# Graph layer with a sort by node: part sizes 16, 64 and 20 batches, counting of the second part moved between the placings of the first, and a shorter sequence for the tables

## Chip, cores and metric

One core of one Trainium2 chip. The metric is the device time of the program in microseconds; for the kernel before it is the median of three runs.

## What is computed

A graph layer on 3125 nodes and 103125 edges of 32 features. Each edge belongs to the node `src`. For each node the edges' features are summed, their maximum and their mean taken; a two-layer perceptron follows, then residual and normalisation.

```python
row = edge_index[0]                                   # = src, 103125 entries, in no order
seg_sum = jax.ops.segment_sum(edge_attr, row, num_segments=N)
seg_max = jax.ops.segment_max(edge_attr, row, num_segments=N)
cnt = jax.ops.segment_sum(jnp.ones((edge_attr.shape[0], 1), edge_attr.dtype), row, num_segments=N)
seg_mean = seg_sum / jnp.maximum(cnt, 1.0)
seg_max = jnp.where(cnt > 0, seg_max, 0.0)
h = jnp.concatenate([seg_sum, seg_max, seg_mean, u[batch]], axis=1)
h = jax.nn.relu(h @ W1 + b1)
x = _layernorm(x + h @ W2 + b2, axis=-1)
```

## The kernel before, in words

The kernel sorts the edges by node and then scans them. The edges lie as 806 tiles of 128; 8 tiles are a batch, 10 batches a group, and 100 batches with a rest of 6 tiles are all of them. They are sorted in three parts, `PARTS = [2, 6, 2]` in groups (20, 60 and 20 batches). For each part:

- **Count** (`count_batch`). A node number is split into a high and a low digit (95 x 33). DVE writes one-hots of both digits into a ring of two buffers, `hot_c`; in the first part it writes the high ones alone, while POOL (`offsets_lo`, L425) and ACT (`square_lo` L538, `hot_lo` L545) make the low ones. PE multiplies them into a histogram in `misc_p` (L653).
- **Table** (L952 to L963). DVE copies the histogram to `hist`, scans it to `incl`, splits the row totals into two bf16 halves `tot1` and `tot2`; PE turns these into offsets with two matmuls (L720, L721), and DVE writes `ends` and `starts`.
- **Place** (`place_batch` on DVE, `match_batch` and `turn_batch` on PE, `rank_batch` and `copy_batch` on ACT). For each batch DVE writes the one-hots anew (`hot_batch`, ring `hot`). PE counts each tile's steps (L664) and transposes the one-hots (L670); ACT copies both out of PSUM (L513, L518). PE matches every edge of a tile with the others (L681, L682), and ACT sums that to ranks (L529). DVE scans the steps to running starts (L855) and splits these in two bf16 parts (L859, L861), PE looks each edge's entry up (L689, L690), and DVE picks and adds (L865, L868, L873) to the place of each edge in the sorted array.
- **Scatter** (POOL, L438). One indirect DMA for each tile writes its 128 edges to their places in `sorted_s` in DRAM. `rows` and `place` are rings of ten batches: DVE's place of batch b waits for batch b - 10 to have landed.
- **Heads, scan, carry, mend.** DVE and PE mark where nodes begin, DVE scans the sorted rows in chunks of up to 134 columns (L1086, L1088), with 32 sums and 32 maxima a chunk, and POOL fetches each node's last entry (L478).

The order is written out by hand in two lists. `PLAN` is read by PE, ACT and DVE and says between which batches of placing (pairs in `("place", a, b)`) counts, heads, scans and so on stand; `POOL_PLAN` does the same for POOL. SP loads the rows of the edges, one group ahead, and the sorted chunks, all in one queue, in order. Each engine works through its own instructions in order and waits on semaphores: PE's count waits for `c_hot`, DVE's next one-hot in the ring of two for `c_used`, POOL for `place_ready`.

In the kernel before, the second part's 60 batches are counted in one block behind batch 19's place, after the constants that the later stages need (`late_constants`) and the split of the other keys (`split_keys`). The first part's table is read by ACT's DMA too, but nothing on the way to the first scatter waits for that.

Of the kernel before, what the change touches and what calls it, by code (L numbers as in the profile page):

```python
# [23 lines left out]
BF16 = mybir.dt.bfloat16  # L24
# [29 lines left out]
PARTS = [2, 6, 2]  # L54
# [11 lines left out]

FIRST_GROUP = [sum(PARTS[:s]) for s in range(NP_ + 1)]
M = [PARTS[s] * GT + (RT if s == NP_ - 1 else 0) for s in range(NP_)]
CHUNKS = []
for _m in M:  # L70
# [19 lines left out]
PLAN = [("count", 0), ("place", 0, 10), ("count", 1), ("load", 0), ("place", 10, 13), ("heads", 0), ("place", 13, 15),  # L90
        ("scan", 0, 0), ("place", 15, 17), ("scan", 0, 1), ("carry", 0), ("place", 17, 20),
# [9 lines left out]
POOL_PLAN = [("scatter", 0, 2), ("scatter", 2, 4), ("mend", 0), ("scatter", 4, 6), ("scatter", 6, 8), ("scatter", 8, 10),  # L101
             ("rest",), ("mend", 1), ("fetch", 0, 0, 1), ("landed",), ("fetch", 0, 1, NODE_J), ("fetch", 1, 0, EARLY_J),
             ("mend", 2), ("fetch", 1, EARLY_J, NODE_J), ("fetch", 2, 0, NODE_J)]
# [9 lines left out]
def gnn_kernel(nc, x, src, edges, u, w1, b1, w2, b2, out):  # L113
# [8 lines left out]
    with ExitStack() as ctx:  # L122
# [21 lines left out]
        above = sb("above", [P, P], BF16)  # L144
# [14 lines left out]
        tot1 = sb("tot1", [P, 1], BF16)  # L159
        tot2 = sb("tot2", [P, 1], BF16)  # L160
# [70 lines left out]
        ht = xs[:, :, :, :].rearrange("p a b c -> p (a b c)")[:, 2 * COLS:4 * COLS].rearrange("p (a b) -> p a b", a=2)  # L231
        y = rs[0:NODE_P, 0, 0:NODE_J, :]
# [86 lines left out]
        def batches(s):  # L319

            return FIRST_GROUP[s] * GB, FIRST_GROUP[s + 1] * GB, s == NP_ - 1

# [17 lines left out]
        def _(sp):  # L340
# [46 lines left out]
            for s in range(NP_):  # L387
                g0, g1 = FIRST_GROUP[s], FIRST_GROUP[s + 1]
# [26 lines left out]
        def _(pool):  # L415
# [31 lines left out]
            def scatter_group(s, g, at_start=False):  # L447
                for k in range(GB):
                    b = g * GB + k
                    pool.wait_ge(place_ready, b + 1)  # L450
# [32 lines left out]
            for step in POOL_PLAN:  # L483
                if step[0] == "scatter":
                    part = max(s for s in range(NP_) if FIRST_GROUP[s] <= step[1])
                    if step[1] == 0:
                        scatter_group(part, 0, at_start=True)
                    if step[2] > 1:
                        with pool.Fori(max(step[1], 1), step[2]) as g:
                            scatter_group(part, g)  # L490
# [16 lines left out]
        def _(act):  # L507
# [45 lines left out]
            square_lo(1, 1)  # L553
            hot_lo(0, 0)
            square_lo(2, 0)
            hot_lo(1, 1)
            with act.Fori(1, a_end // 2 - 1) as q:
                square_lo(q * 2 + 1, 1)
                hot_lo(q * 2, 0)
                square_lo(q * 2 + 2, 0)  # L560
                hot_lo(q * 2 + 1, 1)
            square_lo(a_end - 1, 1)
            hot_lo(a_end - 2, 0)
            hot_lo(a_end - 1, 1)
# [80 lines left out]
        def _(pe):  # L645
            def count_batch(a, par, nt, first, final, s):
# [4 lines left out]
                one_hot = hot if isinstance(a, int) and a == 0 else hot_c  # L651
                for t in range(nt):
                    ins = nc.tensor.matmul(misc_p[0:HI, 0:LO], one_hot[:, par, t, 0:HI], one_hot[:, par, t, HI:P],  # L653
                                           start=first and t == 0, stop=final and t == nt - 1)
                ins.then_inc(c_used, 1)

            def turn_batch(b, par, nt=BT):

                if not (isinstance(b, int) and b < 1):
                    pe.wait_ge(hot_ready, b)  # L660
                    pe.wait_ge(steps_ready, b)
                by_tile = steps_p[0:HI, 0:LO * BT].rearrange("p (l t) -> p l t", t=BT)
                for t in range(nt):
                    ins = nc.tensor.matmul(by_tile[:, :, t], hot[:, par, t, 0:HI], hot[:, par, t, HI:P],  # L664
# [4 lines left out]
                for t in range(nt):  # L669
                    ins = nc.tensor.transpose(hot_tp[:, t * P:(t + 1) * P], hot[:, par, t, :], ident_b[:, :])  # L670
                ins.then_inc(hot_tr, 1)

            def match_batch(b, par, nt=BT):

                pe.wait_ge(hot_t_ready, b + 1)
                for h in range(2):
# [6 lines left out]
                    ins.then_inc(match_ready, 1)  # L683
                pe.wait_ge(parts_ready, b + 1)
# [9 lines left out]
            for step in PLAN:  # L694
                if step[0] == "count":
# [3 lines left out]
                    if s >= 1:  # L699
# [3 lines left out]
                    count_batch(a0, 0, BT, True, False, s)  # L703
                    count_batch(a0 + 1, 1, BT, False, False, s)
                    if not short:
                        a1 -= 2
                    with pe.Fori(a0 + 2, a1, 2) as a:
                        count_batch(a, 0, BT, False, False, s)
                        count_batch(a + 1, 1, BT, False, False, s)
                    if short:  # L710
                        count_batch(a1, 0, RT, False, True, s)
                    else:
# [7 lines left out]
                    nc.tensor.matmul(misc_p[0:HI, 64:65], above[0:HI, 0:HI], tot1[0:HI, :], start=True, stop=False)  # L720
                    nc.tensor.matmul(misc_p[0:HI, 64:65], above[0:HI, 0:HI], tot2[0:HI, :],  # L721
# [494 lines left out]
```

## Time and profile before

| | us |
|---|---|
| median of 3 runs (lowest, highest) | 1180.85 (1180.33, 1181.16) |
| profiled execution, its own time | 1178.61 |
| its span | 1176.8 |
| busy in it: PE, DVE, ACT, POOL | 586.0, 768.6, 390.5, 877.8 |
| POOL's 806 scatters, busy | 789.1 |
| granted TensorE clock, mean | 0.559 of full |

PE, DVE, ACT and POOL are TensorE, VectorE, ScalarE and GpSimd. "Busy" counts the time in which an engine executes; POOL's span for an indirect DMA is the time in which it makes the descriptors, and between two of them stands a short "issue" time in which it waits for nothing that the profile shows. In a timeline, the brackets say how long the engine was idle before a row and which work released it. DVE often waits for POOL in this trace, where the ring of places is full.

### The profile page before, as it was taken

The page shows a single profiled execution, that of the slowest core. Times are in us where ns is not written, and L with a number is a line of the kernel's source. Part 1 is how long each engine was busy: PE and PEld are TensorE (multiplying, and loading weights), DVE is VectorE, ACT ScalarE, POOL GpSimd, SP SyncE. Part 2 cuts the span into 40 slices and gives each one's busy share as a digit, 9 for nine tenths or more (in the row PEclk, how much of TensorE's full clock was granted, in tenths as well). Part 3 has the DMA queues.
Part 4 walks back from the last instruction along what each step waited for, and adds up shares of the span by engine and source line. Part 5 has one row for each costly group of instructions (what it writes and reads, how often), then busy time and mean ns, then how long its engine had stood idle before and what let it go on. Part 6 is the DMA issues. An engine that isn't in the chain of part 4 may idle for free.

```text
span 1176.8 us, 20277 instructions
## 1 busy us (share of the span) xinstructions
PE 586.0 (50%) x5866; PEld 504.7 (43%) x5869; DVE 768.6 (65%) x2019; ACT 390.5 (33%) x1891; POOL 877.8 (75%) x913
## 2 busy tenths in 40 slices
PE   6877566665427774444436746544413321600036
PEld 5776455655326764333435716533412221500014
DVE  8778599877897754444339757533349999743913
ACT  6666400243326663333320605433302221400003
POOL 4677777777777777777777777777777777777774
PEclk9987555555565555555555555555555555555559
DMA  2001101030321101011010101101045544003511
GB/s 89 13 13 35 35 13 35 15 124 14 125 72 66 35 13 38 13 35 35 13 35 15 35 13 35 36 13 35 14 169 214 234 165 155 17 12 115 211 28 46
DMA packets 37709, 71.47 MB, mean 61 GB/s; under 512 B 17319, under 2 KB 31552, under 8 KB 35746
## 3 DMA queue, kind: packets, MB, share of 16 engines
q1 hardware_dynamic: 6370, 28.50, 7.2%
q0 software_dynamic: 28288, 15.81, 5.7%
q10 hardware_dynamic: 3008, 26.67, 5.6%
q8 instruction: 16, 0.26, 0.1%
q14 instruction: 27, 0.22, 0.1%
HBM read 30.33 MB, written 40.59 MB: 60 GB/s over the span
## 4 chain that ended last, share of the span: by engine, by line
POOL 66%; issue 24%; DVE 5%; PE 1%; POOLq 1%; DMA 1%; DVEq 1%; ACT 0%
POOL sorted L438 60%; POOL got L478 4%; DVE hot_c L823 3%; POOL feat L478 2%; DVE hot_c L827 1%; PE misc_p L653 1%; DMA sorted<-rows,place 1%; DVEq L940 0%; POOL mended L469 0%; DMA got<-scanned,at_n 0%; DVEq L827 0%; POOLq L450 0%; POOLq L453 0%; POOLq L445 0%; POOLq L444 0%
## 5 line engine op out<-in xcount | busy, mean ns | idle before, releaser
L438 POOL DMA_INDIRECT sorted<-rows,place x806 | 789.1, 979 | 257.1 <-issue 243.9
L529 ACT ACTIVATE rank_of<-match 128x128 bf16<-128x128 f32 x806 | 209.6, 291 | 417.0 <-PE match L682 233.6
L681 PE MATMUL match<-hot_t 128*128 128x128 bf16 x806 | 173.5, 304 | 112.6 <-ACT hot_t L518 112.6
L689 PE MATMUL entry_p<-part,hot_t 95*128 95x33 bf16 x806 | 112.7, 242 | 218.0 <-DVE part L861 218.0
L689 PEld LDWEIGHTS entry_p<-part,hot_t 95*128 95x128 bf16 x806 | 98.4, 126 | 229.2 <-DVE part L861 228.8
L529 ACT ACTIVATION_READ_ACCUMULATOR rank_of<-match 128x1 f32 x806 | 180.0, 223 | 0.0
L682 PE MATMUL match<-before,ident_b 128*128 128x128 bf16 x806 | 176.0, 307 | 0.0
L681 PEld LDWEIGHTS match<-hot_t 128*128 128x128 bf16 x806 | 113.1, 142 | 136.1 <-issue 129.3
L873 DVE TENSOR_TENSOR place<-base,rank 128x8 f32 (+2 forms) x101 | 17.4, 172 | 198.7 <-POOLq L445 157.0
L518 ACT COPY hot_t<-hot_tp 128x1024 bf16<-128x1024 bf16 (+1 forms) x101 | 102.0, 1010 | 46.1 <-PE hot_tp L670 45.8
L682 PEld LDWEIGHTS match<-before,ident_b 128*128 128x128 bf16 x806 | 115.9, 144 | 0.8 <-issue 0.6
L690 PE MATMUL entry_p<-part,hot_t 95*128 95x33 bf16 x806 | 112.9, 242 | 0.0
L653 PE MATMUL misc_p<-hot_c 128*95 128x33 bf16 x798 | 82.5, 248 | 51.1 <-DVE hot_c L827 47.9
L670 PE MATMUL hot_tp<-ident_b,hot 128*128 128x128 bf16 x806 | 103.5, 308 | 0.0
L690 PEld LDWEIGHTS entry_p<-part,hot_t 95*128 95x128 bf16 x806 | 100.3, 128 | 0.0
L653 PEld LDWEIGHTS misc_p<-hot_c 128*95 128x95 bf16 x798 | 71.4, 189 | 62.6 <-DVE hot_c L827 37.6
L513 ACT COPY steps<-steps_p 95x264 f32<-95x264 f32 (+1 forms) x101 | 38.0, 377 | 173.4 <-PE steps_p L664 173.0
L823 DVE TENSOR_TENSOR hot_c<-const_p,hi_b 128x760 bf16<-128x760 f32 x100 | 93.2, 938 | 3.2 <-PE misc_p L653 2.3
L823 DVE TENSOR_TENSOR hot<-const_p,hi_b 128x760 bf16<-128x760 f32 (+1 forms) x101 | 94.8, 939 | 0.0
L670 PEld LDWEIGHTS hot_tp<-ident_b,hot 128*128 128x128 bf16 x806 | 84.9, 149 | 0.0
L664 PE MATMUL steps_p<-hot 128*95 128x33 bf16 x806 | 83.6, 271 | 1.1
L855 DVE TENSOR_TENSOR_SCAN runs<-const_p,steps 95x297 f32<-95x297 f32 x101 | 78.0, 772 | 3.5
(172 smaller groups left out, 865.3 us busy)
## 6 DMA issues: line engine op xcount, KB each, us to landing
scanned<-rs ACTq DMA_DIRECT2D x4, 3840.0 KB
sorted<-rows,place POOLq DMA_INDIRECT x806
rows<-in_edge_attr SPq DMA_DIRECT2D x20, 640.0 KB
xs<-sorted SPq DMA_DIRECT2D x4, 1920.0 KB, 15.2
scanned<-rs ACTq DMA_DIRECT2D x2, 2560.0 KB
scanned<-rs ACTq DMA_DIRECT2D x1, 4288.0 KB
xs<-sorted SPq DMA_DIRECT2D x2, 1280.0 KB, 9.0
xs<-sorted SPq DMA_DIRECT2D x1, 2144.0 KB, 8.3
```

The costliest lines, as they stand in the source:

```text
L438: pool.indirect_dma_start(out=sorted_d[s], out_offset=bass.IndirectOffsetOnAxis(ap=place[0:n, slot, t:t + 1], axis=0), in_=rows[0:n, slot, ...
L518: nc.scalar.copy(hot_t[:, par, 0:nt, :].rearrange("p a b -> p (a b)"), hot_tp[:, 0:nt * P]).then_inc(hot_t_ready, 1)
L529: ins = nc.scalar.activation(rank_of[:, par, t, :], match[h][:, (t % (BT // 2)) * P:(t % (BT // 2) + 1) * P], ACT.Relu, accum_out=rank[:, ...
L653: ins = nc.tensor.matmul(misc_p[0:HI, 0:LO], one_hot[:, par, t, 0:HI], one_hot[:, par, t, HI:P], start=first and t == 0, stop=final and t ...
L664: ins = nc.tensor.matmul(by_tile[:, :, t], hot[:, par, t, 0:HI], hot[:, par, t, HI:P], start=True, stop=True)
L670: ins = nc.tensor.transpose(hot_tp[:, t * P:(t + 1) * P], hot[:, par, t, :], ident_b[:, :])
L681: nc.tensor.matmul(o, hot_t[:, par, t, :], hot_t[:, par, t, :], start=True, stop=False)
L682: ins = nc.tensor.matmul(o, ident_b[:, :], before[:, :], start=False, stop=True)
L689: nc.tensor.matmul(o, hot_t[0:HI, par, t, :], part1[0:HI, par, :, t], start=True, stop=False)
L690: ins = nc.tensor.matmul(o, hot_t[0:HI, par, t, :], part2[0:HI, par, :, t], start=False, stop=True)
L823: ins = v.tensor_tensor(dst[:, 0:nt, 0:HI], ramp_p.unsqueeze(1).to_broadcast([P, nt, HI]), hi_b[:, bass.ds(c, nt)].unsqueeze(2).to_broadca ...
L855: v.tensor_tensor_scan(flat(runs), keep_p[0:HI, :], flat(steps), 0.0, ALU.mult, ALU.add).then_inc(dve_step, 1)
```

## The change

The parts are now 16, 64 and 20 batches. The first part's 16 batches of one-hots are written into a place of their own each, `kept`, which lies in the scan's output buffer `rs` (not yet used then); steps, transposes and `picked` of batches 0 to 15 read them there, so `hot_batch` is left out for batches 1 to 15. The second part's 64 batches are counted inside the placing of batches 1 to 15, four or five in each (`AHEAD`), with `late_constants` and the second split behind batch 0's place. The table takes the totals as fp32 and one matmul, and writes `starts` in one operation. The loops of these stretches are written out as straight code on PE, DVE and ACT, and on POOL in group 1, in which the first part ends.

```diff
-PARTS = [2, 6, 2]
+PARTS = [16, 64, 20]
...
+FIRST = [sum(PARTS[:s]) for s in range(NP_ + 1)]
+KEPT = FIRST[1]
+AHEAD = [FIRST[1] + (FIRST[2] - FIRST[1]) * max(b - 1, 0) // (KEPT - 1) for b in range(KEPT + 1)]
+LATE = 2
+M = [PARTS[s] * BT + (RT if s == NP_ - 1 else 0) for s in range(NP_)]
...
-PLAN = [("count", 0), ("place", 0, 10), ("count", 1), ("load", 0), ("place", 10, 13), ("heads", 0), ("place", 13, 15),
-        ("scan", 0, 0), ("place", 15, 17), ("scan", 0, 1), ("carry", 0), ("place", 17, 20),
+PLAN = [("count", 0), ("place", 0, 8), ("count", 1), ("load", 0), ("place", 8, 12), ("heads", 0), ("place", 12, 15),
+        ("scan", 0, 0), ("place", 15, 16), ("carry", 0), ("place", 16, 20),
...
-POOL_PLAN = [("scatter", 0, 2), ("scatter", 2, 4), ("mend", 0), ("scatter", 4, 6), ("scatter", 6, 8), ("scatter", 8, 10),
+POOL_PLAN = [("scatter", 0, 1), ("scatter", 1, 2), ("scatter", 2, 4), ("mend", 0), ("scatter", 4, 6), ("scatter", 6, 8),
+             ("scatter", 8, 10), ("rest",), ("mend", 1), ("fetch", 0, 0, 1), ("landed",), ("fetch", 0, 1, NODE_J),
...
-        above = sb("above", [P, P], BF16)
+        above = sb("above", [P, P])
...
+        kept = rs[:, :, :, :].rearrange("p a b c -> p (a b c)").bitcast(BF16)[:, 0:KEPT * BT * P].rearrange(
+            "p (b t e) -> p b t e", b=KEPT, t=BT)
+
+        def hot_of(b, par):
+            return kept[:, b, :, :] if isinstance(b, int) and b < KEPT else hot[:, par, :, :]
...
             for s in range(NP_):
-                g0, g1 = FIRST_GROUP[s], FIRST_GROUP[s + 1]
+                g0, g1 = FIRST[s] // GB, FIRST[s + 1] // GB
...
             def hot_lo(a, par):
                 act.wait_ge(lo_sq_ready, a + 1)
-                if not (isinstance(a, int) and a < 2):
-                    act.wait_ge(c_used, a - 1)
-                dst = hot if isinstance(a, int) and a == 0 else hot_c
-                nc.scalar.activation(dst[:, par, :, HI:P], lo_sq[:, par, :, :], ACT.Relu, bias=1.0,
+                nc.scalar.activation(kept[:, a, :, HI:P], lo_sq[:, par, :, :], ACT.Relu, bias=1.0,
...
-                    nc.tensor.matmul(misc_p[0:HI, 64:65], above[0:HI, 0:HI], tot1[0:HI, :], start=True, stop=False)
-                    nc.tensor.matmul(misc_p[0:HI, 64:65], above[0:HI, 0:HI], tot2[0:HI, :],
-                                     start=False, stop=True).then_inc(offs_ready, 1)
+                    nc.tensor.matmul(misc_p[0:HI, 64:65], above[0:HI, 0:HI], incl[0:HI, LO - 1:LO],
+                                     start=True, stop=True).then_inc(offs_ready, 1)
...
+                    if first_b < KEPT:
+                        match_tiles(0, 0)
+                        for b in range(first_b, last_b):
+                            ahead = list(range(AHEAD[b], AHEAD[b + 1]))
+                            entry_tiles(b, b % 2)
+                            if AHEAD[b] == FIRST[1] and ahead:
+                                pe.wait_ge(table_ready, 1)
+                            for a in ahead[:1]:
+                                count_batch(a, a % 2, BT, a == FIRST[1], a == FIRST[2] - 1, 1)
+                            turn_batch(b + 1, (b + 1) % 2)
+                            for a in ahead[1:-LATE]:
+                                count_batch(a, a % 2, BT, False, a == FIRST[2] - 1, 1)
+                            if b + 1 < last_b:
+                                match_tiles(b + 1, (b + 1) % 2)
+                            for a in ahead[1:][-LATE:]:
+                                count_batch(a, a % 2, BT, False, a == FIRST[2] - 1, 1)
+                        continue
...
             def count_batch(a, par, s, nt=BT):
-                if not (isinstance(a, int) and a < 2):
+                if s > 0:
                     dve.wait_ge(c_used, a - 1)
...
-                if nxt:
+                if nxt and not (isinstance(b, int) and b + 1 < KEPT):
                     hot_batch(b + 1, 1 - par, nxt)
+                for a in ahead:
+                    count_batch(a, a % 2, 1)
...
-                    st.inc(v.tensor_copy(hist[0:HI, :], misc_p[0:HI, 0:LO]))
-                    st.wait(dve)
-                    st.inc(v.tensor_tensor_scan(incl[0:HI, :], ones_lo[0:HI, :], hist[0:HI, :], 0.0, ALU.mult, ALU.add))
-                    st.wait(dve)
-                    st.inc(v.tensor_copy(tot1[0:HI, :], incl[0:HI, LO - 1:LO]))
-                    st.wait(dve)
-                    v.tensor_tensor(tot2[0:HI, :], incl[0:HI, LO - 1:LO], tot1[0:HI, :], ALU.subtract).then_inc(hist_read, 1)
+                    v.tensor_tensor_scan(incl[0:HI, :], ones_lo[0:HI, :], misc_p[0:HI, 0:LO], 0.0, ALU.mult, ALU.add)
+                    v.tensor_copy(hist[0:HI, :], misc_p[0:HI, 0:LO]).then_inc(hist_read, 1)
...
+                    if 2 * q < KEPT:
+                        for b in range(2 * q, 2 * q_last):
+                            ahead = list(range(AHEAD[b], AHEAD[b + 1]))
+                            place_batch(b, b % 2, b % GB, st.n, ring_used=b >= GB, ahead=ahead[:1])
+                            st.n += BSTEPS
+                            if b == 0:
+                                late_constants()
+                                dve.wait_ge(key_loaded, 32)
+                                dve.wait_ge(key_tail, 16)
+                                split_keys(EARLY, TILES, 2)
+                            for a in ahead[1:]:
+                                count_batch(a, a % 2, 1)
+                        continue
```

The order of the instructions at the two places that matter most. First, PE from the program's start to the first match; `hot`, `hot_c` and `rs` (that is `kept`) are the one-hots, `misc_p` the histogram. Before:

```order
L653 MATMUL misc_p<-hot 95x33 x8
L653 MATMUL misc_p<-hot_c 95x33 x8
L707 UNCONDITIONAL_BRANCH
L707 ISA
L653 MATMUL misc_p<-hot_c 95x33 x8
L648 REGISTER_ALU
L653 MATMUL misc_p<-hot_c 95x33 x8
L707 REGISTER_ALU
L707 COMPARE_AND_BRANCH
L653 MATMUL misc_p<-hot_c 95x33 x16
L664 MATMUL steps_p<-hot 95x33 x8
L670 MATMUL hot_tp<-ident_b,hot 128x128 x8
```

and with the change, the same stretch and the two rows behind it:

```order
L654 MATMUL misc_p<-rs 95x33 x128
L667 MATMUL steps_p<-rs 95x33 x8
L673 MATMUL hot_tp<-ident_b,rs 128x128 x8
L733 MATMUL misc_p<-incl,above 95x1
L688 MATMUL match<-hot_t 128x128
```

The loop over pairs of counting batches is 128 matmuls in a row (16 batches of 8), and one matmul for the offsets stands ahead of the match.

Second, DVE in one batch of placing (batch 1), from the copy of the last starts to the place. Before:

```order
L852 COPY steps<-runs 95x33
L855 SCALAR_TENSOR_TENSOR runs<-const_p,steps 95x297
L859 CAST part<-runs 95x297
L861 TENSOR_TENSOR part<-runs,part 95x297
L823 TENSOR_TENSOR hot<-const_p,hi_b 128x8x95
L827 TENSOR_TENSOR hot<-const_p,lo_b 128x8x33
L865 TENSOR_TENSOR picked<-entry_p,hot 128x264
L868 TENSOR_REDUCE base<-picked 128x8
L873 TENSOR_TENSOR place<-base,rank 128x8
```

and with the change, batch 1 and the first of the three counting one-hots behind it:

```order
L876 COPY steps<-runs 95x33
L879 SCALAR_TENSOR_TENSOR runs<-const_p,steps 95x297
L883 CAST part<-runs 95x297
L885 TENSOR_TENSOR part<-runs,part 95x297
L849 TENSOR_TENSOR hot_c<-const_p,hi_b 128x8x95
L853 TENSOR_TENSOR hot_c<-const_p,lo_b 128x8x33
L891 TENSOR_TENSOR picked<-entry_p,rs 128x264
L894 TENSOR_REDUCE base<-picked 128x8
L899 TENSOR_TENSOR place<-base,rank 128x8
L849 TENSOR_TENSOR hot_c<-const_p,hi_b 128x8x95
L853 TENSOR_TENSOR hot_c<-const_p,lo_b 128x8x33
```

The pair that wrote the next batch's one-hots (`hot`) now writes those of a counting batch (`hot_c`), and two or three more such pairs stand behind each place than the one shown.

## Rows read from the trace of the kernel before

**Rows 1.** The page, chain that ended last: share of the span by engine.
```profile
POOL 66%; issue 24%; DVE 5%; PE 1%; POOLq 1%; DMA 1%; DVEq 1%; ACT 0%
```

**Rows 2.** Groups of POOL: out<-in xcount | busy us, mean ns | idle before <-releasers.
```profile
L438 POOL DMA_INDIRECT sorted<-rows,place x806 | 789.1, 979 | 257.1 <-issue 243.9 <-DVE place L873 12.6 <-DMA sorted<-rows,place 0.6
```

**Rows 3.** Timeline of POOL, scatters: start us, duration us, engine and line, [idle before].
```profile
33.54 1.14 POOL L438 DMA_INDIRECT sorted<-rows,place  x1 [11.70 <-DVE place L873]
...
44.08 0.97 POOL L438 DMA_INDIRECT sorted<-rows,place  x1 [0.30 <-issue]
...
137.70 0.97 POOL L438 DMA_INDIRECT sorted<-rows,place  x1 [0.30 <-issue]
...
239.78 0.96 POOL L438 DMA_INDIRECT sorted<-rows,place  x1 [0.30 <-issue]
...
1068.26 1.09 POOL L438 DMA_INDIRECT sorted<-rows,place  x1 [0.30 <-issue]
```

**Rows 4.** The chain in order of time, 25 to 33 us: start us, us, what.
```profile
25.13 0.83 PE misc_p L653 x8
...
27.51 1.02 ACT hot_t L518
...
28.58 0.29 PE match L681
...
30.47 0.07 PE entry_p L689
...
32.45 0.18 DVE place L873
```

**Rows 5.** Timeline of ACT, PE and DVE in the count of the first part.
```profile
5.81 0.41 ACT L545 ACTIVATE hot<-lo_sq 128x264 bf16<-128x264 bf16 x1
...
8.32 0.41 ACT L545 ACTIVATE hot_c<-lo_sq 128x264 bf16<-128x264 bf16 x1
...
6.37 0.80 PE L653 MATMUL misc_p<-hot 128*95 128x33 bf16 x8 [6.37 <-ACT hot L545]
...
4.18 0.95 DVE L823 TENSOR_TENSOR hot<-const_p,hi_b 128x760 bf16<-128x760 f32 x1
...
7.32 1.81 DVE L823 TENSOR_TENSOR hot_c<-const_p,hi_b 128x760 bf16<-128x760 f32 x2 [1.33 <-PE misc_p L653]
```

**Rows 6.** Timeline of PE and DVE at the first table; the groups by form, one fp32 matmul.
```profile
27.34 0.22 PE L721 MATMUL misc_p<-tot,above 95*95 95x1 bf16 x1
...
29.79 0.47 DVE L861 TENSOR_TENSOR part<-runs,part 95x297 bf16<-95x297 f32 x1
...
L762 PE MATMUL misc_p<-ident,last 128*64 128x128 f32 x3 | 1.3, 422 | 117.3 <-DVE last L1096 117.3
```

**Rows 7.** Timeline of DVE, batch 2 of the placing.
```profile
38.46 0.19 DVE L852 COPY steps<-runs 95x33 f32<-95x33 f32 x1
...
40.32 0.94 DVE L823 TENSOR_TENSOR hot<-const_p,hi_b 128x760 bf16<-128x760 f32 x1
...
43.93 0.17 DVE L873 TENSOR_TENSOR place<-base,rank 128x8 f32 x1 [0.25 <-DVE base L868]
```

**Rows 8.** Timeline of DVE and PE, constants, split and start of the second count.
```profile
143.01 0.43 DVE L904 CAST ramp<-ramp_i 128x512 f16<-128x512 int32 x1 [0.18 <-issue]
...
148.18 0.95 DVE L823 TENSOR_TENSOR hot_c<-const_p,hi_b 128x760 bf16<-128x760 f32 x1 [0.33 <-DVE lo_b L885]
...
149.38 0.94 DVE L823 TENSOR_TENSOR hot_c<-const_p,hi_b 128x760 bf16<-128x760 f32 x1
...
150.72 0.83 PE L653 MATMUL misc_p<-hot_c 128*95 128x33 bf16 x8 [0.30 <-DVE hot_c L827]
```

**Rows 9.** Timeline of DVE and POOL, place and first scatter of batch 96.
```profile
998.88 0.17 DVE L873 TENSOR_TENSOR place<-base,rank 128x8 uint32<-128x8 f32 x1
...
1020.30 0.97 POOL L438 DMA_INDIRECT sorted<-rows,place  x1 [0.31 <-issue]
```

**Rows 10.** Groups by form, the scans of the second part's chunks.
```profile
L1086 DVE TENSOR_TENSOR_SCAN rs<-misc_p,rs,xs 128x120 f32<-128x120 f32 x96 | 42.2, 440 | 0.3
```

More of the change, by code:

```diff
@@ L65 @@
 RING_J = 5
-FIRST_GROUP = [sum(PARTS[:s]) for s in range(NP_ + 1)]
-M = [PARTS[s] * GT + (RT if s == NP_ - 1 else 0) for s in range(NP_)]
+FIRST = [sum(PARTS[:s]) for s in range(NP_ + 1)]
+assert FIRST[-1] == N_BATCH and all(b % 2 == 0 for b in FIRST)
+KEPT = FIRST[1]
+AHEAD = [FIRST[1] + (FIRST[2] - FIRST[1]) * max(b - 1, 0) // (KEPT - 1) for b in range(KEPT + 1)]
+LATE = 2
+M = [PARTS[s] * BT + (RT if s == NP_ - 1 else 0) for s in range(NP_)]
 CHUNKS = []
@@ L449, in scatter_group @@
                     b = g * GB + k
+                    if isinstance(g, int):
+                        s = max(p for p in range(NP_) if FIRST[p] <= b)
                     pool.wait_ge(place_ready, b + 1)
@@ L484, in _ @@
                 if step[0] == "scatter":
[L485 to L489, printed above, removed]
+                    part = max(s for s in range(NP_) if FIRST[s] <= step[1] * GB)
+                    if step[2] == step[1] + 1:
+                        scatter_group(part, step[1], at_start=step[1] == 0)
+                    else:
+                        assert FIRST[part + 1] >= step[2] * GB
+                        with pool.Fori(step[1], step[2]) as g:
                             scatter_group(part, g)
@@ L552, in _ @@
             square_lo(0, 0)
[L553 to L564, printed above, removed]
+            for a in range(1, a_end):
+                square_lo(a, a % 2)
+                hot_lo(a - 1, (a - 1) % 2)
+            hot_lo(a_end - 1, (a_end - 1) % 2)
             for step in PLAN:
@@ L650, in count_batch @@
                     pe.wait_ge(c_hot_lo, a + 1)
-                one_hot = hot if isinstance(a, int) and a == 0 else hot_c
+                one_hot = kept[:, a, :, :] if s == 0 else hot_c[:, par, :, :]
                 for t in range(nt):
-                    ins = nc.tensor.matmul(misc_p[0:HI, 0:LO], one_hot[:, par, t, 0:HI], one_hot[:, par, t, HI:P],
+                    ins = nc.tensor.matmul(misc_p[0:HI, 0:LO], one_hot[:, t, 0:HI], one_hot[:, t, HI:P],
                                            start=first and t == 0, stop=final and t == nt - 1)
@@ L698, in _ @@
                     tables += 1
-                    if s >= 1:
+                    if s >= 2:
                         pe.wait_ge(table_ready, s)
@@ L702, in _ @@
                         pe.wait_ge(carry_ready, carries)
[L703 to L709, printed above, removed]
+                    if s == 0:
+                        for a in range(a1):
+                            count_batch(a, a % 2, BT, a == 0, a == a1 - 1, s)
+                    elif s >= 2:
+                        count_batch(a0, 0, BT, True, False, s)
+                        count_batch(a0 + 1, 1, BT, False, False, s)
+                        if not short:
+                            a1 -= 2
+                        with pe.Fori(a0 + 2, a1, 2) as a:
+                            count_batch(a, 0, BT, False, False, s)
+                            count_batch(a + 1, 1, BT, False, False, s)
                     if short:
                         count_batch(a1, 0, RT, False, True, s)
-                    else:
+                    elif s >= 2:
                         count_batch(a1, 0, BT, False, False, s)
```

68 lines of the change are left out of this document (29 added, 39 removed).

## Prediction

> **What bounds the kernel now.** I read the page's chain first, then the waits and the POOL rows, then the start in order of time, then how far the placing runs ahead. The chain that ended last is 66% POOL and 24% "issue" [rows 1], and the issue time is POOL's own: its 806 scatters are busy 789.1 us, 979 ns each, with 243.9 us of issue time between them, and wait for another engine 12.6 us in all [rows 2]. Nearly all of that is one wait: the first scatter starts at 33.54, and from there scatter follows scatter, 0.97 and 0.30 of issue in most, until the last at 1068.26 [rows 3]. So a batch of 8 tiles costs POOL some 10.2 to 10.5 us (10.54 for batch 0), and the kernel's time is the time to the first scatter, plus a full POOL queue, plus a tail that hangs on the last scatter. Only two things can move it: when the first scatter starts, and whether POOL is ever left without places.
>
> The way to the first scatter is counting (20 batches), then one batch of placing. The last counting batch ends at 25.13 + 0.83 = 25.96, and from there the chain goes over PE (steps, transposes), ACT (hot_t), PE (match, entry) and DVE (picked, base, place) to the place at 32.45 and the scatter 1.09 later [rows 4]. The table (histogram, scan, offsets) isn't on it.
>
> **The change, part by part.**
>
> *Counting, 16 batches in place of 20.* PE starts its first batch at 6.37 and its 20th at 25.13 [rows 4, 5], 0.987 us a batch. This pace comes from the two buffers: DVE has its next one-hots held 1.33 us by PE [rows 5]. ACT alone goes at (8.32 - 5.81) / 3 = 0.837 us as long as it waits for no buffer [rows 5]; DVE writes only the high halves here, two in 1.81 and one in 0.95, so 0.86 apart [rows 5]; a whole one-hot takes 149.38 - 148.18 = 1.20 [rows 8]. With a place kept for each of 16 batches both run without PE. DVE's 16th ends near 4.18 + 15 x 0.86 + 0.95 = 18.0, ACT's at 5.81 + 15 x 0.837 + 0.41 = 18.8, and PE's count, 0.83 long, at 19.7. Against 25.96 that is 6.3 us earlier. Bounds: 4 x 0.987 = 3.9 if the pace stays, and 6.8 if PE's own 0.80 a batch were the limit. I take 6.3, since the first four ACT rows already show the pace. Keys to split ahead shrink from 168 to 136 columns and `above` grows to fp32; both are about 0.1 us with opposite sign, 0.
>
> *Shorter chain to the table.* It is hidden. Parts of batch 0 are ready at 29.79 + 0.47 = 30.26, and the matches before the entries end at about 30.47 [rows 6, 4], so DVE's chain has 0.2 us to spare and making it shorter gives nothing. What goes is two tiny DVE operations; the offsets' product becomes one fp32 matmul in place of two bf16 ones that end at 27.56. The nearest row is an fp32 matmul of 128x128 at 422 ns [rows 6], so it ends near 27.3 + 0.4 = 27.7, 0.1 later, and one DVE operation fewer before `runs` gives that back. I take 0, with -0.1 and +0.5 as bounds (at +0.5 the entries wait for the parts). The Trainium skill, FP8 and Floating Point Precision, has true fp32 as four passes through the array; by that rule the one matmul is twice the work of the two it replaces, and the two passes more, at 0.22 each like the bf16 one [rows 6], would end it 0.4 us later than now, 0.2 of that past the matches: 1174.8 for 1174.6.
>
> *Batch 1.* Late constants and the second split now stand behind place 0. They took 143.01 to 148.18, 5.2 us [rows 8], 5.3 with 670 columns. Then 38.46 to 40.32 = 1.9 us of placing up to the parts, 1.3 for one counting one-hot, which covers the entries on PE, and 0.9 for picked and base (32.45 - 30.47 less 16 entries of 0.07) [rows 4, 7, 8]: place 1 starts 0.35 (the place itself and the step to the next operation) + 5.3 + 1.9 + 1.3 + 0.9 = 9.8 us behind place 0. POOL wants batch 1 at 1.09 + 10.54 = 11.6 behind place 0, and needs the place 1.09 before that, at 10.5. It fits by 0.7 us: cost 0, bound 2.
>
> *Batches 1 to 15, with 64 counting batches in them.* The placing's period is 5.5 us now (38.46 to 43.93, and so on) [rows 7]. On DVE the one-hots of the next batch go, and four or five counting one-hots of 1.20 come in. By DVE's own rows: 0.3 + 1.9 + 1.3 + 0.9 = 4.4 with the first of them, plus 3 x 1.2 = 8.0 us; with five, 9.2. Mean over the 15 (64 / 15 = 4.27): 8.4. PE has matches 1.9 (28.58 to 30.47), entries 1.1 (16 of 0.07), steps and transposes 1.5 (25.96 to 27.49) [rows 4] and 4.27 x 0.83 of counting = 8.0 a batch at most, under DVE's mean. PE waits in order for DVE's second counting one-hot (with five: the third) before the next matches. Behind place b that is 0.3 + 1.2 and a count 0.8, then 3.9 from the first match to the place (28.58 to 32.45) [rows 4]: 6.2 us, 7.4 where there are five, earlier than DVE's 8.0 or 9.2. So DVE sets the period, it is under POOL's 10.2, and the lead grows by 1.8 us a batch, to some 27 at batch 16. The cover for all this counting is only POOL's longer batch; without it, it would cost 64 x 1.2 = 77 us.
>
> *What goes later.* Count 1 as a block disappears; POOL waited for nothing there (its waits for places are 12.6 us in all, 11.70 of them the first) [rows 2, 3], so this gives 0. *Second part 64 batches, in four chunks of 128 columns for 120.* A scan takes 440 ns at 120 [rows 10]; in proportion at most 0.03 more, x 256 = 7.5 us on DVE. The lead there is lowest at batch 96, 1020.30 - 998.88 = 21.4 [rows 9]. It falls to 14 or more: 0. One chunk for two in the first part, with 128 columns: no more work. *SP's queue:* rows of group 2 now stand behind the load of part 0, which waits for 16 landed batches; POOL reads them four batches, about 40 us, later, so 0. *The tail* hangs on the last scatter and has the same sizes: 0.
>
> *POOL's code.* Group 1 becomes straight code like group 0. Group 0 took 137.70 - 33.54 = 104.2 us, group 1, a loop, 239.78 - 137.70 = 102.1 [rows 3]. Batch 0's first scatter took 1.14 us and batch 1's first 0.97, both in the same kind of code [rows 3], so the code alone doesn't make one longer; I put the 2.1 down to scatters that meet DVE's work: cost 0, bound 2.1. How often the new pattern of DVE meets POOL can shift either way by as much.
>
> **Sum.** The profiled execution took 1178.61 (span 1176.8 and 1.8 around it), so it becomes 1172.3. The median of the runs, 1180.85, lies 2.2 above it: 1180.85 - 6.3 = **1174.6 us**.
>
> **The rivals.**
> 1. *The pace of counting doesn't rise*: POOL's offsets and ACT's two operations hold each other at 0.99. For it: ACT's later rows are at that pace. Against: there they waited for PE's buffer. Gain 3.9: 1176.9. Chance 0.08.
> 2. *Straight code on POOL costs 2.1 us a group*: 1176.7. For it: group 0 against group 1. Chance 0.07.
> 3. *Batch 1 comes late*, since only 0.7 us are to spare and a wait for the fp32 offsets or a slower split of the keys eats them: 2 us, 1176.6. Chance 0.06.
> 4. *The other side: the counting starves POOL.* DVE, PE and the two buffers of hot_c work in series, so that each of 4.27 counts costs 1.2 + 0.83 + 0.1 = 2.1 us: period 5.5 - 1.3 + 9.0 = 13.2. It decides from a period of 10.2 us, where the lead stops growing; at 13.2 POOL loses 14 x 3.0 = 42 us: 1217. For it: PE waits in order, and the lead begins at 1 us. Against: 60 batches of count 1 went at 1.20 each with PE's 0.83 beside it [rows 8]. Chance 0.05.
>
> The forecast keeps 0.74, with 1172.6 to 1176.6 as its own range (contention of POOL with DVE, +-2).
>
> **How the numbers follow.** A measurement of this kernel can tell about 0.2%, 2.4 us, from no change, so faster means below 1178.5. The forecast and rivals 1 to 3 lie there, but two rivals at once, or one with a larger price, would not: faster 0.90, same 0.05, slower 0.05. The range goes from 1172.3 to 1177.9 and leaves out rival 4 and some of the pairs.
>
> **What would show it right or wrong.** First scatter at 27.3 (33.54 - 6.3); last counting batch on PE ends at 19.7; place 1 at least 1.1 us ahead of its scatter; places 2 to 15 each 8.0 or 9.2 us apart; no wait of POOL for places but the first; group 1 on POOL about 102 us. Wrong: a first scatter later than 29.5, a second wait of POOL for a place, or a last counting batch with ACT still 0.99 apart. If the first scatter is 6 us earlier and the end isn't, something on POOL between takes it back.

## The result, and the profile after

The changed kernel takes 1175.6 us (median of 7 runs, 1171.49 to 1178.18), beside 1181.16 for the kernel before in the same session: ratio 0.9946, interval 0.9927 to 0.9965. It is faster by 0.54%. The forecast was 1174.6. The profiled execution took 1171.49, with a span of 1169.7; 1172.3 was forecast for it. It is the fastest of the seven, so its trace flatters the change a little: taken from the ratio, the gain is 6.4 us.

From the page of the kernel after, part 4 and the row of the scatters:

```profile
POOL 67%; issue 23%; DMA 4%; DVE 3%; PE 2%; POOLq 1%; ACT 0%; DVEq 0%
...
L447 POOL DMA_INDIRECT sorted<-rows,place x806 | 788.5, 978 | 255.8 <-issue 244.5
```

The waits of POOL: what it waited for, us in total, times, longest.

```profile
POOL sorted L447 <- issue: 244.5, 802, 0.3
...
POOL sorted L447 <- DVE place L899: 10.4, 1, 10.4
```

POOL's own work is what it was [rows 1, 2]: 788.5 us of scatters for 789.1, 244.5 of issue for 243.9. Its waits for DVE fall from 12.6 to 10.4 us, and that is one wait. It isn't shorter by much because POOL now ends its own part of the counting earlier too; what counts is when it ends.

The chain in order of time, from the last counting batches to the first scatters (start us, us, what):

```profile
17.90 1.44 PE misc_p L654 x16
19.34 0.67 PE steps_p L667 x8
20.01 0.87 PE hot_tp L673 x8
20.90 1.02 ACT hot_t L530
21.96 0.29 PE match L688
...
25.88 0.18 DVE place L899
26.12 0.84 issue
26.96 1.14 POOL sorted L447
```

Counting ends at 19.34 for 25.96, and from its end to the place it takes 6.54 us for 6.49 [rows 4]. The first scatter starts at 26.96 for 33.54, so 6.58 us earlier, and the span is 7.1 shorter. From the first scatter to the last (1061.07) there are 1034.1 us for 1034.7 [rows 3], and behind the last 108.6 for 108.5. The time went where the forecast said, out of the stretch ahead of the first scatter; the 0.6 us between the scatters is less than that stretch varies from one execution to another (below).

The timeline of DVE, places 0 to 3 and 16, what stands behind place 0, and one cast twice:

```profile
25.88 0.17 DVE L899 TENSOR_TENSOR place<-base,rank 128x8 uint32<-128x8 f32 x1
25.96 0.42 DVE L930 CAST ramp<-ramp_i 128x512 f16<-128x512 int32 x1
26.30 0.42 DVE L931 CAST ramp<-ramp_i 128x512 f32<-128x512 int32 x1
...
27.45 0.51 DVE L904 CAST key_f<-key_i 128x670 f32<-128x670 int32 x1
...
29.62 0.84 DVE L911 SCALAR_TENSOR_TENSOR lo_b<-hi_f,key_f 128x670 bf16<-128x670 f32 x1
30.49 0.19 DVE L876 COPY steps<-runs 95x33 f32<-95x33 f32 x1
...
34.53 0.17 DVE L899 TENSOR_TENSOR place<-base,rank 128x8 uint32<-128x8 f32 x1
...
39.23 0.32 DVE L883 CAST part<-runs 95x297 bf16<-95x297 f32 x1
...
42.24 0.17 DVE L899 TENSOR_TENSOR place<-base,rank 128x8 uint32<-128x8 f32 x1
...
49.94 0.17 DVE L899 TENSOR_TENSOR place<-base,rank 128x8 uint32<-128x8 f32 x1
...
158.97 0.17 DVE L899 TENSOR_TENSOR place<-base,rank 128x8 f32 x1 [0.33 <-DVE base L894]
...
160.26 0.55 DVE L883 CAST part<-runs 95x297 bf16<-95x297 f32 x1
```

The timeline of POOL, with the first scatters of batches 0, 1 and 16:

```profile
26.96 1.14 POOL L447 DMA_INDIRECT sorted<-rows,place  x1 [10.38 <-DVE place L899]
28.41 0.98 POOL L447 DMA_INDIRECT sorted<-rows,place  x1 [0.31 <-issue]
29.70 1.61 POOL L447 DMA_INDIRECT sorted<-rows,place  x1 [0.30 <-issue]
...
38.06 0.97 POOL L447 DMA_INDIRECT sorted<-rows,place  x1 [0.30 <-issue]
...
191.83 0.97 POOL L447 DMA_INDIRECT sorted<-rows,place  x1 [0.31 <-issue]
```

Read side by side, they give the lead, the time from the start of a batch's place to the start of its first scatter: 38.06 - 34.53 = 3.5 us at batch 1, 32.9 at batch 16. The period, from one place to the next, is 7.70 with four counting batches (34.53, 42.24, 49.94) and 8.90 with five; POOL takes 10.2 to 10.3 a batch, so the lead grows. Its lowest value later is 16.1 us, at batch 96 (21.4 before [rows 9]).

### The profile page after: what moved, and what is told of

The parts are those of the page before. It is cut to its first block, busy times and chain, and to the rows that moved or that the text cites. A ratio compares the mean times of both kernels' runs of the same rounds, so it can differ in the third digit from the quotient of the medians.

```text
span 1169.7 us, 19548 instructions
## 1 busy us (share of the span) xinstructions
PE 591.0 (51%) x5869; PEld 504.8 (43%) x5869; DVE 738.6 (63%) x1923; ACT 386.2 (33%) x1883; POOL 874.7 (75%) x909
## 4 chain that ended last, share of the span: by engine, by line
POOL 67%; issue 23%; DMA 4%; DVE 3%; PE 2%; POOLq 1%; ACT 0%; DVEq 0%
POOL sorted L447 64%; POOL got L489 3%; DMA sorted<-rows,place 2%; DVE rs L1111 1%; DVE rs L1113 1%; PE misc_p L654 1%; DMA xs<-sorted 1%; DMA got<-scanned,at_n 0%; DMA scanned<-rs 0%; POOLq L461 0%; POOL mended L480 0%; POOLq L464 0%; POOLq L454 0%; POOLq L126 0%; POOLq L453 0%
## 5 line engine op out<-in xcount | busy, mean ns | idle before, releaser
L447 POOL DMA_INDIRECT sorted<-rows,place x806 | 788.5, 978 | 255.8 <-issue 244.5
L688 PE MATMUL match<-hot_t 128*128 128x128 bf16 x806 | 175.9, 304 | 97.6 <-ACT hot_t L530 97.6
L698 PEld LDWEIGHTS entry_p<-part,hot_t 95*128 95x128 bf16 x806 | 96.4, 125 | 292.5 <-DVE part L885 291.9
L899 DVE TENSOR_TENSOR place<-base,rank 128x8 f32 (+2 forms) x101 | 17.5, 173 | 244.0 <-POOLq L454 201.0
L699 PEld LDWEIGHTS entry_p<-part,hot_t 95*128 95x128 bf16 x806 | 99.7, 127 | 0.0
L673 PE MATMUL hot_tp<-ident_b,hot 128*128 128x128 bf16 x678 | 88.0, 310 | 0.0
L849 DVE TENSOR_TENSOR hot_c<-const_p,hi_b 128x760 bf16<-128x760 f32 (+1 forms) x85 | 79.8, 939 | 0.3 <-issue 0.3
L849 DVE TENSOR_TENSOR hot<-const_p,hi_b 128x760 bf16<-128x760 f32 (+1 forms) x85 | 79.8, 938 | 0.0
L654 PE MATMUL misc_p<-hot_c 128*95 128x33 bf16 x678 | 67.1, 247 | 18.3 <-DVE hot_c L853 17.5
L654 PEld LDWEIGHTS misc_p<-hot_c 128*95 128x95 bf16 x678 | 60.6, 191 | 27.8 <-DVE hot_c L853 20.0
L673 PEld LDWEIGHTS hot_tp<-ident_b,hot 128*128 128x128 bf16 x678 | 72.2, 150 | 0.0
L667 PE MATMUL steps_p<-hot 128*95 128x33 bf16 x678 | 71.5, 273 | 1.1
```

The lines of the kernel that those rows point to most:

```text
L447: pool.indirect_dma_start(out=sorted_d[s], out_offset=bass.IndirectOffsetOnAxis(ap=place[0:n, slot, t:t + 1], axis=0), in_=rows[0:n, slot, ...
L654: ins = nc.tensor.matmul(misc_p[0:HI, 0:LO], one_hot[:, t, 0:HI], one_hot[:, t, HI:P], start=first and t == 0, stop=final and t == nt - 1)
L667: ins = nc.tensor.matmul(by_tile[:, :, t], one_hot[:, t, 0:HI], one_hot[:, t, HI:P], start=True, stop=True)
L673: ins = nc.tensor.transpose(hot_tp[:, t * P:(t + 1) * P], one_hot[:, t, :], ident_b[:, :])
L688: nc.tensor.matmul(o, hot_t[:, par, t, :], hot_t[:, par, t, :], start=True, stop=False)
L698: nc.tensor.matmul(o, hot_t[0:HI, par, t, :], part1[0:HI, par, :, t], start=True, stop=False)
```

## The experiments

Three sessions; the kernel before ran in each (1180.76, 1182.17 and 1179.84), and each ratio is against it. The theory: the gain is the earlier end of the counting, and interleaving the second count is free as long as DVE's period stays under POOL's. Against it stood that the shorter chain brings part of the gain, that the counts in between cost something hidden, and that the pace comes from something other than the ring.

**The changed kernel again.** 

> The changed kernel once more, as the reference for the others on this chip. Theory (the gain is the earlier first scatter): first scatter at 26.9 to 27.0 us, about 6.5 us ahead of the kernel before, and the time 5 to 8 us under it. Rival (part of the gain came from shorter scatters later on in the one profiled execution): the stretch from first to last scatter differs from that trace's 1034.1 us by more than 1 us in either direction.

It took 1174.19, ratio 0.9942 (0.9929 to 0.9955). First scatter at 26.97, first to last 1036.6, where the first trace has 1034.1. That is the sign named for the rival: 2.5 us of the first trace's short time were a matter of that one execution. The ratio shows that the gain itself doesn't rest on them.

> The changed kernel again, on the same chip as the two others: first scatter at 26.97, time about 0.994 of the kernel before.

1172.96, ratio 0.9944 (0.9931 to 0.9957), first scatter at 26.95. The three ratios agree. The first scatter is the same within 0.02 us, while the stretch of scatters varies by 2.5 us over the three traces (1034.1, 1036.6, 1034.5) and what stands behind the last scatter by 1.5 (108.6, 109.7, 108.2). These two stretches spread the times, the start doesn't.

**The old chain to the table** (`tot1`, `tot2`, two bf16 matmuls, `ends` before `starts`):

```diff
-        nc.tensor.matmul(misc_p[0:HI, 64:65], above[0:HI, 0:HI], incl[0:HI, LO - 1:LO], ...)
+        nc.tensor.matmul(misc_p[0:HI, 64:65], above[0:HI, 0:HI], tot1[0:HI, :], start=True, stop=False)
+        nc.tensor.matmul(misc_p[0:HI, 64:65], above[0:HI, 0:HI], tot2[0:HI, :], ...)
...
```

> The changed kernel with the old sequence for the tables (copy, scan, two totals, two bf16 matmuls, ends, starts). Theory (the table is hidden behind transposes, hot_t and matches): the place of batch 0 stays 6.5 us behind the end of counting, first scatter within 0.2 us of 26.96, time within noise of the changed kernel. Rival (the shorter sequence is part of the gain): place 0 comes 0.5 to 1.0 us later, the four operations that are gone being 0.15 to 0.2 us each.

1174.58, ratio 0.9948 (0.9935 to 0.9960). Place 0 at 25.83 for 25.88, first scatter at 26.92. The shorter chain gives nothing: the matches, behind ACT's copy of `hot_t`, end at the same time.

**The waits of the ring put back**, the first part's one-hots still in places of their own:

```diff
+                if a >= 2:
+                    act.wait_ge(c_used, a - 1)
...
-                if s > 0:
+                if s > 0 or a >= 2:
                     dve.wait_ge(c_used, a - 1)
```

> The changed kernel with the waits of the ring of two put back in the count of the first part: DVE and ACT wait for PE's count of batch a - 2 though each batch has a place of its own. Theory (the free pace is 2.3 of the 6.6 us): 0.987 us a batch again, last counting batch ends at 6.23 + 15 x 0.987 + 0.83 = 21.9 in place of 19.3, first scatter at 29.5. Rival (the pace comes from straight code in place of loops, or ACT's own pace): counting stays at 0.837 and the first scatter at 27.0.

1176.02, ratio 0.9956 (0.9943 to 0.9968). Its chain in order of time (start us, us, what):

```profile
8.07 0.84 PE misc_p L656 x8
...
8.93 0.96 DVE rs L851
...
18.30 0.96 DVE rs L851
19.31 0.83 PE misc_p L656 x8
20.16 0.83 PE misc_p L656 x8
20.99 0.67 PE steps_p L669 x8
...
28.61 1.15 POOL sorted L447
```

The counting ends 1.65 us later than without the waits, not 2.5. The waits do hold the pace, but not alone: with them it is 0.93 us a batch, and the kernel before had 0.987 with the same waits. What is left of the faster pace, 15 x 0.057 = 0.86 us, comes with what else differs in this count: it is straight code, and the one-hots lie in other places. The same stretch of the chain in the kernel before shows where it goes:

```profile
8.33 0.84 PE misc_p L653 x8
...
9.20 0.07 DVEq L823
...
9.31 0.96 DVE hot_c L823
```

PE's and DVE's rows are as long in both, 0.84 and 0.96. But from PE's end to DVE's next one-hot it takes 0.14 us in the loop, 0.07 of them in DVE's sequencer (DVEq), and 0.02 in the straight code. That comes once for every two batches, 0.12 us, which is the whole 0.06 a batch. The place in which the one-hots lie would rather have changed the length of the rows. So the trace points to the loop; a loop with the waits and places of this run wasn't run.

**The second part's 64 batches counted in one block**, behind batch 15 (the block order that the other parts use, from part 1 on):

```diff
-AHEAD = [FIRST[1] + (FIRST[2] - FIRST[1]) * max(b - 1, 0) // (KEPT - 1) for b in range(KEPT + 1)]
+AHEAD = [FIRST[1]] * (KEPT + 1)
...
-                    elif s >= 2:
+                    elif s >= 1:
...
```

> The changed kernel with the second part's 64 batches counted in one block behind batch 15 (loops as in the kernel before), not inside the placings. Theory (interleaving is what lets the first part be so short): places 1 to 15 come 5.5 us apart, place 15 near 111.5 us, then 64 x 1.2 = 77 us of one-hots, 3.6 for the table and 4.4 for placing, so place 16 near 197 where POOL wants its scatter at 192: POOL stalls once, 3 to 9 us, and the time rises by as much. Rival (POOL's lead covers the block as it did with 20 batches, the interleaving gives nothing): no wait of POOL for a place but the first, same time.

1179.05, ratio 0.9979 (0.9968 to 0.9989). Its POOL timeline at batch 16:

```profile
190.72 0.97 POOL L447 DMA_INDIRECT sorted<-rows,place  x1 [0.30 <-issue]
196.16 0.96 POOL L447 DMA_INDIRECT sorted<-rows,place  x1 [4.47 <-DVE place L899]
```

Places now stand 5.5 us apart and place 15 is done at 111.24, but place 16 comes only at 195.20, behind 64 x 1.2 of counting. POOL stands still for 4.47 us, of which 0.30 is issue. Beside the changed kernel this costs 4.9 us of time. So the interleaving brings nothing by itself (with a first part of 20 batches POOL had 239.78 - 227.53 = 12.3 us of lead left behind the block); it is what lets the first part be 16 batches rather than 20. With the block, the stall takes most of the earlier start back.

**Each counting one-hot of the second part written twice**, the second time into a place that nobody reads (more work, none left out):

```diff
+                if s == 1:
+                    one_hots(spare[:, par, :, :], a * BT, nt, True)
```

> The changed kernel with every counting one-hot of the second part written twice on DVE (once more to a place that nobody reads). Theory (DVE sets the placing's period in batches 1 to 15, and it costs nothing as long as it is under POOL's 10.2 us): the period was 7.70 and 8.90 for four and five counts, so 2.9 + 1.2 a count; doubled it is 12.5 and 14.9, place 15 near 218 and place 16 near 235 in place of 159, where POOL wants its scatter at 192: +44 us in all. Rival (PE or the ring of two sets the period and DVE has idle time in it): less than half of that.

1217.49, ratio 1.0297 (1.0272 to 1.0322). Its waits of POOL:

```profile
POOL sorted L450 <- DVE place L904: 57.0, 17, 10.4
```

DVE's period is now 12.3 with four counts and 14.7 with five, POOL waits at batch 0 and at each of batches 2 to 16, place 15 is at 216.57 and place 16 at 233.28. Beside the changed kernel's ratio the price is some 42 us, and the waits say the same: 57.0 less the first one of 10.4 and 16 times 0.3 of issue. This is what rival 4 feared, reached by another way: not by counts in series with PE, which didn't occur, but by more work on DVE. It shows that POOL starves where the period passes its 10.2, and that the change keeps 1.3 to 2.5 us a batch away from it.

**One one-hot more in each of batches 1 to 15**, unread as well:

```diff
+                if s == 1 and a in AHEAD[1:]:
+                    one_hots(spare[:, par, :, :], a * BT, nt, True)
```

> The changed kernel with one more one-hot (not read by anyone) on DVE in each of batches 1 to 15, 18 us of DVE work in all. Theory: periods of 8.9 and 10.1 us, still under POOL's 10.2, so the lead grows more slowly (near 15 us at batch 16 in place of 33) and the time stays within noise of the changed kernel. Rival (POOL's scatters get longer with DVE's load, or the lead is eaten at batch 1): +3 us or more.

1177.38, ratio 0.9960 (0.9947 to 0.9974). The lead is 16.0 us at batch 15 and POOL never stands still, yet the ratio is 0.0018 (2 us) above the changed kernel's, where nothing was expected; the intervals overlap, so this is at the edge of what they can tell. In its trace the first 80 scatters take 104.38 us for 103.37: one in seven or eight takes 1.15 us for 0.97, some 9.1 us apart, which is about DVE's period. So more work on DVE behind POOL's cover isn't quite free: 1.0 us of the 2 stands in these rows, and the rest may be the spread between executions.

**Steps and transposes of batch 0 inside the count**, behind counting batch 2:

```diff
+                            if a == 2:
+                                pe.wait_ge(const_ready, 1)
+                                turn_batch(0, 0)
...
-                    if s == 0:
-                        turn_batch(0, 0)
```

> The changed kernel with the steps and transposes of batch 0 on PE behind counting batch 2, not behind the last one. Theory (from the end of counting the way is PE transposes, hot_t on ACT, matches; take these away and the table's sequence is the bound, about 0.9 us shorter): counting still ends near 19.4, since PE has 0.13 us to spare in each batch, parts ready near 22.8, place 0 at 25.0, first scatter at 26.1, time 0.9 us less. Rival (PE has nothing to spare and counting ends 1.5 us later): first scatter at 27.5 or more.

1174.40, ratio 0.9932 (0.9917 to 0.9947). The chain in order of time:

```profile
10.21 5.15 PE misc_p L654 x64
...
17.89 1.45 PE misc_p L654 x16
19.37 0.22 DVE incl L972
...
19.82 0.46 PE misc_p L733 x2
20.40 0.26 DVE starts L976
...
21.24 0.78 DVE runs L879
22.05 0.32 DVE part L883
22.40 0.48 DVE part L885
22.92 0.22 PE entry_p L698
...
26.15 1.14 POOL sorted L447
```

The first scatter comes 0.82 us earlier, and the chain has changed hands: it runs over the table, which was hidden before. (The times are too close to tell 0.8 us; the trace shows it.) Only here would a shorter table be worth something. It also shows how little slack the table had, under 1 us. And it shows that PE doesn't set the pace of the counting: it counts on at once after the 1.5 us of other work and ends the counting at the same time, since it catches up at 5.15 / 8 = 0.64 us a batch, with ACT's one-hots 0.83 apart.

**The constants and the split behind place 3**, the counts in batches 4 to 15 (one execution only):

```diff
-AHEAD = [FIRST[1] + (FIRST[2] - FIRST[1]) * max(b - 1, 0) // (KEPT - 1) for b in range(KEPT + 1)]
+AHEAD = [FIRST[1] + (FIRST[2] - FIRST[1]) * max(b - 4, 0) // (KEPT - 4) for b in range(KEPT + 1)]
...
-                            if b == 0:
+                            if b == 3:
                                 late_constants()
```

> The changed kernel with the late constants and the second split behind place 3 in place of place 0, and the 64 counts spread over batches 4 to 15. In the changed kernel the scatter number 2 takes 1.61 us and the third comes 1.91 behind it, in every trace, while DVE does the split. Theory (the split on DVE holds that one scatter up, 0.6 us): batch 0 on POOL takes 10.5 us in place of 11.1, and a scatter of about 1.6 us stands in batches 1 or 2, at the time of the split. Rival (it belongs to the start of POOL's straight code): the second scatter still takes 1.6 us. The end of the kernel moves by less than 1 us in both.

1177.25, which as a single time says nothing of a gain or loss; first scatter at 26.95. The question was the scatter of 1.61 us at 29.70. It is gone: batch 0 takes POOL 10.38 us for 11.10. The trace's POOL scatters, then DVE's operations at the new place of the split:

```profile
42.61 1.04 POOL L447 DMA_INDIRECT sorted<-rows,place  x1 [0.30 <-DVE place L899]
43.95 1.28 POOL L447 DMA_INDIRECT sorted<-rows,place  x1 [0.30 <-issue]
45.53 0.97 POOL L447 DMA_INDIRECT sorted<-rows,place  x1 [0.30 <-issue]
...
43.88 0.51 DVE L904 CAST key_f<-key_i 128x670 f32<-128x670 int32 x1
44.43 0.51 DVE L906 TENSOR_SCALAR hi_f<-key_f 128x670 f32<-128x670 f32 x1
44.98 0.57 DVE L908 TENSOR_SCALAR hi_f<-hi_f 128x670 f32<-128x670 f32 x1
```

A long scatter moved with the split, though it is only 0.3 us longer than the others, not 0.6, and the scatter beside L911 kept 0.97. That it goes with DVE's work and not with the first pass through POOL's code is shown; which operation does it isn't.

**A first part of 12 batches, and of 14**, both with the early turn, with rows loaded further ahead, and with `PLAN` and `POOL_PLAN` fitted to the new sizes:

```diff
-PARTS = [16, 64, 20]
+PARTS = [12, 64, 24]
...
-                g0, g1 = FIRST[s] // GB, FIRST[s + 1] // GB
+                g0, g1 = -(-FIRST[s] // GB), -(-FIRST[s + 1] // GB)
...
```

> Parts of 12, 64 and 24 batches, with the early turn of batch 0, and SP's rows loaded one group further ahead of the chunks. Theory: four counting batches fewer at 0.834 give 3.3 us, the early turn 0.8: first scatter near 22.8 us. Five or six counts stand in each of batches 1 to 11, periods of 8.9 and 10.1 us against POOL's 10.2 to 10.4, so the lead stays at 3 to 7 us and POOL doesn't stall; the last part's scans are 32 columns longer, 4 us, in the 10 us that the tail has there. Time 4 us under the changed kernel, near 1170. Rival (the lead is eaten between batches 1 and 12, or the tail's slack is): several waits of POOL for places, or a wait of POOL behind the last part's scan; time the same or more.

> The same with parts of 14, 64 and 22 batches. Theory: two counting batches fewer, 1.7 us, and the early turn, 0.8: first scatter near 24.5 us, period 8.8 us in the mean, lead never under 3.5 us, time 2.5 us under the changed kernel. Rival: as for 12, but with more room, so a loss here would point to the tail or to SP's order, not to the lead.

With 12: 1168.74, ratio 0.9911 (0.9895 to 0.9927). With 14: 1169.51, ratio 0.9912 (0.9898 to 0.9927). The changed kernel in the same session had 0.9944 (0.9931 to 0.9957). POOL's timeline and waits with 12:

```profile
22.72 1.15 POOL L447 DMA_INDIRECT sorted<-rows,place  x1 [9.57 <-DVE place L899]
```

```profile
POOL sorted L447 <- DVE place L899: 10.5, 4, 9.6
```

The first scatter comes 4.23 us earlier than with 16. The 64 counts now stand in 11 batches, and the lead, 3.5 us at batch 1, grows no further than about 6 and is 2.1 at batch 12, less than the 3 expected, but never runs out. With 14 the first scatter is at 24.44 and the lead at batch 14 is 17.5. With 16 batches and the early turn it stood at 26.15 (above), so each batch fewer brings the first scatter forward by 0.86 us. Both beat the changed kernel, by 3.5 to 4.2 us, of which 0.8 is the early turn; with 12 there is hardly any cover left, and the two can't be told apart by their times.

## Why the prediction was right, point by point

- **What bounds it**: right. POOL is the chain, and of the two things named (the start of the first scatter, POOL left without places) the first moved by 6.58 us and the second didn't occur.
- **Counting**: 6.3 us forecast, 6.62 measured (25.96 to 19.34). The term was mis-sized by 0.3: PE began 0.14 earlier, and ACT's last two one-hots stand 0.32 apart, not 0.84, with no square left to make between them, so that PE's last two batches take 1.44 and not 1.67. Its make-up was also off. By the runs the 6.62 are 4 x 0.987 = 3.95 for four batches fewer, 1.65 for the waits of the ring, 0.86 with what else differs (the loop, as the trace points to it) and 0.14 for the start. The prediction put the whole rise of the pace down to the two buffers, and that was wrong by a third. The sum didn't suffer, since it was built on ACT's own pace (0.837 forecast, 0.835 in ACT's rows now), which holds whatever made the old pace slower. A first part of 20 batches with the new way of counting wasn't run.
- **Chain to the table at 0**: right, shown by putting the old one back. The fp32 product took 0.42 us, as the nearest row had it [rows 6], and stands in the trace as two records. By the Trainium skill (FP8 and Floating Point Precision, TensorE Precision Notes) true fp32 is four passes, which I had priced at 0.22 each like the bf16 matmul, 0.88 in all; the trace has half of that, so the row was the better guide. Its 0.2 us, 1174.8 for 1174.6, is too little for the times to tell; the chain shows that the entries didn't wait for it.
- **Batch 1**: place 1 forecast 9.8 us behind place 0, measured 8.65. The lead of 0.7 over what POOL needs was in fact above 2. The term of constants and split was mis-sized: 4.5 us, not 5.3. The 5.2 held 0.33 of idle time behind the old split, which the new one doesn't have, and three of the old operations (L905, L878 and L882 of the kernel before) were some 0.5 us longer together than they are now. The step from the place to the next operation was taken as 0.35 and is 0.08.
- **Period of batches 2 to 15**: forecast 8.0 and 9.2, measured 7.70 and 8.90 (8.74 for the last); the count of 1.20 is right, the fixed part is 2.9 for 3.2. DVE sets it, as forecast, and the lead at batch 16 is 32.9 for 27.
- **POOL's code**: right. Group 1 as straight code takes 102.72 us, as a loop it took 102.1; 0.6 for the 2.1 of rival 2.
- **Batch 0 on POOL**: taken as 10.54, measured 11.10, since a scatter stands beside the moved split. This was not in the sum. The first 80 scatters together still take 103.37 us for 104.16, so the half microsecond is more than made up by others that are shorter.
- **Tail, scans, SP's queue at 0**: right; 108.6 for 108.5 behind the last scatter, and a lowest lead of 16.1 where 14 or more was forecast.

What reaches the end of the profiled execution is 0.3 us more than forecast ahead of the first scatter and 0.6 from the stretch of scatters, less 0.1 behind it; the other errors lie under POOL's cover. It is 0.8 us below the sum, within the 2.5 us by which the stretch of scatters varies, so that the sum is met this closely is luck. The median of the seven is 1.0 above the forecast; the gain by the ratios, 6.4, 6.8 and 6.6 us in three sessions, agrees with the 6.58 of the first scatter, and each of them is uncertain by 1.5 to 2.3.

## What to carry to other kernels

Where one engine works without a gap, a change pays only through when that engine starts and whether it is ever left without work; move work from ahead of that start to behind it, where the engine without a gap covers it, and check that the period of the engine that carries it stays below. Compute the lead batch by batch, not as a mean: here the block count and the interleaved count have the same total on DVE, and one stalls POOL by 4.2 us. And when the start is shortened, ask what is next in the chain: moving 1.5 us of PE's work out gave 0.82, as the table took over.

## What the runs showed of the hardware

**POOL's descriptors and DVE's work disturb each other.** Most scatters take 0.97 us, some 1.03 to 1.23, one 1.61 beside the split and one 1.73 at 1042.51. DVE pays too. The same cast at L883 takes 0.32 us at 39.23 and 0.55 at 160.26, just ahead of a scatter of 1.15 us at 161.01 (both casts stand among DVE's rows of the kernel after, above). This is no chance meeting: of the 101 casts of that line in the trace, 16 take 0.43 us or more. Each of them runs across the end of a scatter, and the scatter behind it, 0.2 us after the cast's end, takes 1.15.

The Trainium skill (GPSIMD Engine Reference, Specifications) has GpSimd's interfaces to SBUF shared with VectorE, with contention against VectorE's instructions in a 2-port mode or with two inputs from SBUF. The traces agree that the two engines meet. They don't settle which operations do it: the cast reads one input, and no row shows whether it runs in a 2-port mode; L911, which reads two, left its scatter at 0.97 in one place (46.00, with the split behind place 3).

**TensorE's clock made no difference.** The changed kernel had a mean granted clock of 0.621 of full in one profile and 0.813 in another, and a span of 1169.7 us in both. From 500 to 503 us it was at 0.50 (1.2 GHz) in the first and at 1.00 (2.4 GHz) in the second, and the matches, matmuls of 128 columns that each load their own weights, start 0.107 us apart in both. (In the first it had fallen between 234 and 263 us, after PE's busy share had sunk from nine tenths to five.) POOL is the bound, and PE is busy half of the time.

**Straight code against a loop.** With the same waits a counting batch takes 0.93 us for 0.987. DVE answers PE 0.12 us later in the loop, once in two batches, and 0.07 of it is a row of DVE's sequencer that the straight code doesn't have. That it is the loop is read from these rows, not shown by a run of its own.
